# Two-layer graph network on one core: the bias behind the first residuals, another order at the start of the counting stage, and the first weight slice of layer two in halves

## The edit

On GpSimd the bias add stands behind the residuals of tiles 0 and 1. On ScalarE the activation that brings back the Exp table stands ahead of the first five copies of counts; the first split of the output weight stays ahead of group 1 of tile 2, and the other two pieces go behind the split of the transposed y, on VectorE too. VectorE's first signal on `sum_16`, two credits, is given at its start. TensorE counts group 4 of tile 1, after the last transposes of tile 0, ahead of the second half of tile 0's sum. The first slice of `wg` is split in two halves, which stand earlier in the lists of ScalarE and VectorE; the counts that are waited for shift by one. The branch for unusual edge lists gets the matching edits, which are left out.

```diff
+            pool.wait_ge(S["w_split"], KT - 1)
+            residual(0, 0, 0)
+            residual(1, 1, 0)
             pool.wait_ge(S["bias_in"], 16)
             G.tensor_scalar(bias_b[:], bias_b[:], 1.0, None, ALU.add).then_inc(S["bias_rdy"], 1)
-            pool.wait_ge(S["w_split"], KT - 1)
-            for t in range(AHEAD):
-                residual(t, t % 2, t // 2)
+            residual(2, 0, 1)
+            residual(3, 1, 1)
             more_constants()
...
 # ScalarE
+            def back_to_exp():
+                A.activation(ssq[0][:], eps[0:T, 0:1], ACT.Exp)
+            back_to_exp()
             for g in range(NG):
                 act.wait_ge(S["zero_used"], g + 1)
                 A.copy(adj0[...], counts_bank(g)).then_inc(S["zero_out"], 1)
-
-            def back_to_exp():
-                A.activation(ssq[0][:], eps[0:T, 0:1], ACT.Exp)
-            back_to_exp()
             messages(TILES - 1, 1, TILES // 2 - 1)
...
+            def split_first_half(h):
+                cut = slice(HALF * h, HALF * (h + 1))
+                act.wait_ge(S["wg_in"][ORDER[0]], 16)
+                A.copy(wg[ORDER[0]][:, 0, cut], wg_raw[ORDER[0]][:, cut]).then_inc(S["wg_hi_rdy"], 1)
...
                 evicted(2, 0)
-                split_wo()
+                split_wo_of(0)
                 evicted(2, 1)
                 y_split(*tile(0))
+                split_wo_of(1)
+                split_wo_rest()
                 turned(1, 0)
...
                 y_split(*tile(TILES - 2))
+                split_first_half(0)
                 norm2(0, 0)
                 turned(TILES - 1, 0)
                 turned(TILES - 1, 1)
                 elu(*last)
                 turned(TILES - 1, 2)
+                split_first_half(1)
                 y_split(*last, yT_hi2)
                 transposed2(0, 0, 0)
-                split_gat_weights(range(0, 1))
                 norm2(1, 1)
...
 # VectorE
+            dve.sem_inc(S["sum_16"], CREDIT)
...
-            dve.sem_inc(S["sum_16"], CREDIT)
...
             def split_gat_weights(ks):
                 for n, k in enumerate(ORDER[ks.start:ks.stop], ks.start):
-                    dve.wait_ge(S["wg_hi_rdy"], n + 1)
+                    dve.wait_ge(S["wg_hi_rdy"], n + 2)
...
+            def split_first_half(h):
+                cut, k = slice(HALF * h, HALF * (h + 1)), ORDER[0]
+                dve.wait_ge(S["wg_hi_rdy"], h + 1)
+                V.tensor_tensor(wg[k][:, 1, cut], wg_raw[k][:, cut], wg[k][:, 0, cut].bitcast(F32), ALU.subtract).then_inc(S["wg_rdy"], 1)
...
                 summed(*tile(1))
-                split_wo()
+                split_wo_of(0)
                 y_split(*tile(0))
+                split_wo_of(1)
+                split_wo_rest()
                 rows(3, 0)
...
                 y_split(*before)
+                split_first_half(0)
                 z_of(*last)
                 y_of(*last)
                 output_half(TILES - 2, 0, 0)
+                split_first_half(1)
                 y_split(*last, yT_hi2, yT_lo2)
                 output_half(TILES - 2, 0, 1)
-                split_gat_weights(range(0, 1))
                 transposed2(0, 0, 0)
...
 # TensorE
                     if t == 0:
-                        pe.wait_ge(S["wg_rdy"], n + 1)
+                        pe.wait_ge(S["wg_rdy"], n + 2)
...
                 counted(1, 3)
-                summed(1, some=range(half, TILES))(*tile(0))
                 turned(0, 2)
                 counted(1, 4)
+                summed(1, some=range(half, TILES))(*tile(0))
```

More of the change, by code:

```diff
@@ L618, in split_wo_of, with split_wo_rest @@
             def split_wo_of(n):
-                    act.wait_ge(S["wo_in"][n], 32)
-                    A.copy(wo_hi[:, n, :], wo_raw[:, n, :]).then_inc(S["wo_hi_rdy"], 1)
+                act.wait_ge(S["wo_in"][n], 32)
+                A.copy(wo_hi[:, n, :], wo_raw[:, n, :]).then_inc(S["wo_hi_rdy"], 1)
+            def split_wo_rest():
+                act.wait_ge(S["wo_in"][2], 48)
+                A.copy(wo_mix[:], wo_rest[:]).then_inc(S["wo_hi_rdy"], 1)
             def split_wo():
@@ L624, in split_wo @@
                 split_wo_of(1)
-                act.wait_ge(S["wo_in"][2], 48)
-                A.copy(wo_mix[:], wo_rest[:]).then_inc(S["wo_hi_rdy"], 1)
+                split_wo_rest()
             def counts_out(t, b, d, parts=range(3)):
@@ L795, in _ @@
                 transposed2(0, 0, 0)
-                split_gat_weights(range(0, 2))
+                split_first_half(0)
+                split_first_half(1)
+                split_gat_weights(range(1, 2))
                 transposed2(1, 1, 0)
@@ L1038, in summed, with split_wo_of, split_wo_rest @@
                 V.tensor_tensor(sum_16[:], adj_16[:, 0:TILES, mine], adj_16[:, TILES:BLOCKS, mine], ALU.add).then_inc(S["sum_16"], 1)
+            def split_wo_of(n):
+                dve.wait_ge(S["wo_hi_rdy"], n + 1)
+                V.tensor_tensor(wo_lo[:, n, :], wo_raw[:, n, :], wo_hi[:, n, :].bitcast(F32),
+                                ALU.subtract).then_inc(S["wo_split"], 1)
             def split_wo():
[L1041 to L1044, removed]
+                split_wo_of(0)
+                split_wo_of(1)
+                split_wo_rest()
+            def split_wo_rest():
                 dve.wait_ge(S["wo_hi_rdy"], 3)
```

## The computation

```python
# layer 0, relational convolution with a residual
h  = relu(layernorm(x))
n  = ln_weight * h * rsqrt(mean(h**2) + 1e-6)
z  = n @ W_root + bias
for r in range(2):
    w = (edge_type == r)
    z += segment_sum(n[src] @ W_rel[r] * w, dst) / maximum(segment_sum(w, dst), 1)
x  = x + h + elu(z) @ wo_weight
# layer 1, attention
g  = relu(layernorm(x)) @ W
al, ar = g @ a_l, g @ a_r
e  = exp(-leaky_relu(al[src] + ar[dst], 0.1))
o  = segment_sum(e * g[dst], src) / (segment_sum(e, src) + 1e-5)
x  = x + elu(o)
```

## The kernel as it stood

| | |
|---|---|
| median of 3 runs | 509.95 us (509.91 to 511.46) |
| the profiled execution | 512.07 us, span 510.3 us |
| TensorE matmuls | busy 490.9 us, 96% of the span |
| VectorE | 372.3 us, 73% |
| ScalarE | 227.5 us, 45% |
| GpSimd | 78.7 us, 15% |
| mean granted TensorE clock | 0.998 of full speed |

### One profiled run, no edit

One profiled execution on the slowest core, in us unless ns is written; L12 is line 12 of the kernel. 1 busy time (PEld: TensorE's weight loads), 2 busy tenths in 40 slices (PEclk: granted clock), 3 DMA queues, 4 the chain that ended last, 5 costly groups with the idle time before them and its releaser, 6 DMA issues.

```text
span 510.3 us, 7733 instructions
## 1 busy us (share of the span) xinstructions
PE 490.9 (96%) x2953; PEld 422.5 (83%) x2953; DVE 372.3 (73%) x635; ACT 227.5 (45%) x382; POOL 78.7 (15%) x81
## 2 busy tenths in 40 slices
PE   3998999999999999999999999999999999999995
PEld 2888999988899999998778888888887878878785
DVE  4846786599989999997965555556598878777634
ACT  5855444415866666668632222234233323323211
POOL 1092223200000000002000000000083333322400
PEclk9999999999999999999999999999999999999999
DMA  8964254413012335237921111100022232222211
GB/s 254 234 186 139 80 169 142 126 39 99 16 41 86 101 93 166 82 120 260 324 71 40 41 40 44 38 1 0 1 80 82 81 93 70 80 82 80 81 43 45
DMA packets 22187, 49.15 MB, mean 96 GB/s; under 512 B 4799, under 2 KB 10710, under 8 KB 22019
## 3 DMA queue, kind: packets, MB, share of 16 engines
q1 hardware_dynamic: 20879, 44.66, 29.5%
q0 software_dynamic: 1264, 3.93, 2.2%
HBM read 33.05 MB, written 16.85 MB: 98 GB/s over the span
## 4 chain that ended last, share of the span: by engine, by line
PE 78%; DVE 7%; issue 5%; DMA 4%; ACT 3%; POOL 1%; SPq 0%; ACTq 0%; DVEq 0%; POOLq 0%
PE ps L1330 9%; PE ps L1598 9%; PE ps L1600 9%; PE ps L1599 9%; PE ps L1495 7%; PE ps L1579 7%; PE ps L1580 7%; PE ps L1581 7%; PE ps L1399 4%; PE ps L1418 2%; PE ps L1551 2%; DMA xt<-xh_scratch 1%; DMA x_scratch<-xt 1%; PE ps L1553 1%; PE ps L1552 1%
## 5 line engine op out<-in xcount | busy, mean ns | idle before, releaser
L1598 PE MATMUL ps<-h_hi,att_hi 125*125 125x512 f32 (+1 forms) x190 | 73.6, 387 | 0.0
L1599 PE MATMUL ps<-h_lo,att_hi 125*125 125x512 f32 (+1 forms) x190 | 72.7, 382 | 0.0
L1600 PE MATMUL ps<-h_hi,att_lo 125*125 125x512 f32 (+1 forms) x190 | 72.6, 382 | 0.0
L1579 PE MATMUL ps<-wg,gT_hi 128*125 128x512 f32 x160 | 63.8, 399 | 0.6 <-DVE wg L1096 0.6
L1580 PE MATMUL ps<-wg,gT_hi 128*125 128x512 f32 x160 | 63.1, 394 | 0.0
L1581 PE MATMUL ps<-wg,gT_lo 128*125 128x512 f32 x160 | 63.1, 394 | 0.0
L1495 PE MATMUL ps<-msg_hi,adj_hi 125*125 125x288 f32 x180 | 50.3, 304 | 0.8 <-ACT adj_hi L612 0.8
L1495 PE MATMUL ps<-msg_lo,adj_hi 125*125 125x286 f32 x180 | 45.9, 295 | 0.0
L699 ACT ACTIVATE em<-ps,rinv 125x512 f32<-125x512 f32 (+1 forms) x21 | 14.0, 668 | 63.1 <-DVE hp L1201 63.1
L1600 PEld LDWEIGHTS ps<-h_hi,att_lo 125*125 125x125 f32 x190 | 35.3, 186 | 8.0
L1598 PEld LDWEIGHTS ps<-h_hi,att_hi 125*125 125x125 f32 x190 | 35.3, 186 | 7.8
(11 more groups left out here) (216 smaller groups left out, 1080.0 us busy)
## 6 DMA issues: line engine op xcount, KB each, us to landing
xt<-in_x SPq DMA_DIRECT2D x10, 448.0 KB
xh_scratch<-xt SPq DMA_DIRECT2D x10, 448.0 KB
xt<-xh_scratch SPq DMA_DIRECT2D x10, 448.0 KB
x_scratch<-xt SPq DMA_DIRECT2D x10, 448.0 KB
x1t<-x_scratch SPq DMA_DIRECT2D x10, 448.0 KB
xr<-x_scratch SPq DMA_DIRECT2D x10, 448.0 KB
out_x<-xr SPq DMA_DIRECT2D x19, 224.0 KB
wg_raw<-in_L_gnn_W POOLq DMA_DIRECT2D x7, 512.0 KB, 7.4
```

The source lines that it names most:

```text
L1579: M.matmul(to, hi, wg[k][:, 0, cut], start=n == 0, stop=False)
L1598: M.matmul(to, hi[:, s, :], h_hi[:, s, cut], start=s == 0, stop=False)
L1599: M.matmul(to, hi[:, s, :], h_lo[:, s, cut], start=False, stop=False)
L1600: return M.matmul(to, lo[:, s, :], h_hi[:, s, cut], start=False, stop=s == TILES - 1)
```

## Timing with the edit

Change in run time: -0.17%.

| | before | after |
|---|---|---|
| median of 20 runs each | 510.59 us (509.65 to 511.69) | 509.87 us (508.85 to 511.04) |
| the profiled execution | 512.07 us, span 510.3 us | 509.78 us, span 508.0 us |

The ratio is 0.9983, with a 95% interval from 0.9975 to 0.9990: 0.72 us less where 2.7 us were forecast. The kernel before came out at 510.59 us over twenty runs, 0.64 us above the median of the first three, so part of the distance to 507.2 us is the base and not the change. In a second comparison on the chip the changed kernel stood at 509.24 us (12 runs) and the kernel before at 510.74 (23 runs), ratio 0.9970 (0.9956 to 0.9984). The change makes the kernel faster by 0.1 to 0.4%.

What follows compares the result with a forecast made beforehand. TensorE was taken to bound the kernel, busy 96% of the span. The terms 1.4 + 1.9 - 0.6 = 2.7 us came off 509.95, giving 507.2 us, range 505.9 to 508.9.

Steps and rivals of the forecast that it cites:

- the wait for tile 4: Stage one: residuals ahead of the bias add bring tile 4's load earlier, so TensorE's wait of 1.42 us goes.
- the wait at tile 1's sum: Counting stage's opening: counting group 4 ahead of the half sum covers TensorE's 0.77 us wait for its copy.
- The 0.60 us wait for the summed counts: Counting stage's opening: the table load moved into idle time brings the sum some 0.7 us earlier, covering this wait.
- The 0.50 us wait of TensorE: Counting stage's opening: splitting the transposed y before the second output-weight piece covers this wait of 0.50 us.
- the 0.6 us that were taken back: Ahead of the first output product and next y: TensorE, arriving earlier, meets short new waits, about 0.6 us lost.
- The halves of the first weight slice: Layer two's first products: finishing slice 0 earlier only lengthens VectorE's wait for a transfer, so nothing is won.

## Review

### Why the prediction was wrong in size

The forecast was 2.7 us less, 507.2 us; measured were 0.72 us less, 509.87 against 510.59 us, and 1.50 us less in a second comparison (509.24 against 510.74). The direction was right. Two terms of the sum were too large, the wait for tile 4 and the wait at tile 1's sum, and the base lay 0.64 us higher than the three runs that the forecast started from (510.59 against 509.95).

**Main cause of the measured gain.** The one part that is in every trace is the counting stage's opening. From the first counting group to the transposes of y of the ninth tile TensorE took 121.44, 121.45 and 121.47 us in three executions with the old opening and 120.77, 120.75, 120.78 and 120.76 us in four with the new one (two of them the change as it is, one with the bias add put back in front, one with TensorE's order of old): 0.7 us, which is all of the 0.72 us and half of the 1.50. With the bias add put back in front and only the rest of the change kept, the kernel took 510.46 us against 511.03, ratio 0.9985 (0.9974 to 0.9996); twelve further runs of the unchanged code took 510.29 us in the same comparison, so it is the trace that shows that this part stands without the bias.

The part comes from ScalarE. Before, a table load of 1.28 us began at 121.41 behind the last copy of counts, and the last messages could start only at 122.81, although their products ended near 122.0. After, the load stands at 108.47 in time that ScalarE had to spare, and the messages follow their products at 120.11. VectorE waits for these messages; before, then after:

```profile
122.81 0.72 ACT L555 ACTIVATE msg_hi<-ps,stats 125x572 fp32r<-125x572 f32 x1
123.57 0.52 DVE L944 SCALAR_TENSOR_TENSOR root<-ps,stats,bias_b 125x286 f32<-125x286 f32 x1 [1.27 <-ACT msg_hi L555]
...
120.88 0.52 DVE L959 SCALAR_TENSOR_TENSOR root<-ps,stats,bias_b 125x286 f32<-125x286 f32 x1 [0.52 <-ACT msg_hi L557]
```

Its wait falls from 1.27 to 0.52 us, by 0.75 us; its sum of the counts and the one-hot rows behind it come as much earlier against TensorE, whose stretch to the first transposed sum falls from 15.88 to 15.13 us. The earlier signal on the summed counts was not tried apart from the load. Before, ScalarE's first copy of a new counting group waited 0.58 us for that signal and started at 124.30; that is behind the messages, and the sum that TensorE waited for hung on the messages and not on this copy. So the load's place is read from the rows as the cause, and no run moved it alone.

The Trainium skill, "ScalarE: Activation LUTs", section "What ACT_TABLE_LOAD costs", gives about 1283 ns for the load and about 1380 ns more for a drain. This trace agrees with the first (1.28 us) and shows no drain of that size: the copy ahead ends at 121.39, the load starts at 121.41, and the messages begin at 122.81. The measurement decides: 1.4 us in all.

**The step that the load of tile 4 would always cost 1.42 us.** The forecast took the bias add to hold back the residual, store and reload of a tile buffer, and booked TensorE's whole wait ahead of tile 4's transposes. The mechanism was right: with the bias add ahead, the load of tile 4 is issued at 30.85 to 31.20 us, with it behind at 27.77 to 28.99. With the bias behind, the wait was absent in all five traces, and VectorE no longer waited for the load ahead of tile 4's statistics. But the size was taken from one execution. With the bias ahead the wait was 1.42 us in one, 0.66 in a second and nothing in a third, which had the rest of the change. It is the difference of two arrivals. Between the start of tile 2's products and tile 4's transposes TensorE needs 9.53 us if nothing holds it; the stretch was 11.12, 10.37 and 9.53 us, so the cost was 1.59, 0.84 and 0 us, 0.8 us in the mean where 1.4 was booked. The path of tile 4 was 1 us longer in the first (12.07 us from the end of the bias add to the statistics, against 11.07 in the second and 11.05 in the third), and in the third TensorE itself came 0.7 us later. It was the load that was late: SyncE issued it 3.16, 3.14 and 3.15 us behind the first store, and from there to the statistics it took 6.51, 5.54 and 5.51 us. The row of before for the issues of the loads of tiles 4 and 5:

```profile
31.02 4.16 SPq L292 DMA_DIRECT2D xt<-in_x  x4
```

From the start of the statistics to the transposes 8.58 and 8.59 us passed in the two traces with the wait. By that, as an estimate, tile 4 was ready only 0.24 us before TensorE in the third, and 0.85 us or more before it in the five with the bias behind: those are clear of the wait, and the third missed it by chance.

The warning stood in the numbers of before: the profiled execution took 512.07 us, 2.1 us above the median of the same kernel, and a wait that its trace shows may be what made it long. What the bias is worth in the times stays open. With it moved alone the kernel took 509.89 us against 510.29 for the unchanged code in the same comparison, 0.4 us (intervals of either ratio 0.0014 wide to each side); the change with TensorE's order of old took 509.85 against 510.46 with the bias put back, 0.6 us. Beyond the opening's 0.7, next to nothing is left in the comparison of twenty runs and 0.8 us in the second.

The Trainium skill, "DMA: Bandwidth & Descriptors", section "Latency and other measured facts", gives 0.2 us on average and 2 us at high load for an access to HBM. That the load of tile 4 varies by 1 us between executions is of that order; no run here shows why it was late.

**The step that counting group 4, taken earlier, would cover the 0.77 us wait.** It covered nothing. The profile named ScalarE's copy of group 4 as the releaser of TensorE's wait ahead of tile 1's sum. Rows of before:

```profile
131.20 0.59 ACT L612 CAST adj_hi<-ps 125x500 fp32r<-125x500 f32 x1
...
131.77 0.52 DVE L1056 SCALAR_TENSOR_TENSOR zb<-ps,deg,root 125x286 f32<-125x286 f32 x1
```

The copy had ended at 131.79, 0.6 us ahead of TensorE's start at 132.39; VectorE's first z operation, which reads tile 0's sum out of PSUM, ended at 132.29. TensorE writes tile 1's sum into the bank that z reads, and z stood in VectorE's list behind four groups of one-hot rows. The wait was 0.73 us with group 4 counted early and 0.78 us with it counted late. With z one group of rows earlier, the stretch ahead of it fell from 6.17 to 5.62 us, and the copy ended last; half a microsecond of that was still there at the ninth tile's transposes of y (120.26 us from the first counting group, against 120.75). Booking 0.77 us without checking that the named releaser ended just before the wait did was the error.

**The steps that held.** The 0.60 us wait for the summed counts went. It was worth 0.75 us, because without it TensorE also starts the transposes before the products ahead have ended (at 123.54, these end at 123.70). The 0.50 us wait of TensorE for VectorE's split of the transposed y went as well, and the 0.6 us that were taken back for the postponed output-weight pieces came: the stretch between the first two y transposes was 9.60 us against 9.55, so that part is worth nothing. In the trace of the change the weight load of a counting group waits 0.23 us for ScalarE at 137.75 and that of the next y transpose 0.30 us for VectorE at 142.52. The halves of the first weight slice brought nothing that shows, as forecast, though no run left them out alone. VectorE's wait for the transfer was 0.82, 0.52 and 0.46 us without them and 1.55 to 2.38 us with them; TensorE's wait for the eighth slice was 0.60, 0.29 and 0.23 us without and 0.41 to 0.74 us with; and the stretch from the ninth tile's y transposes to the attention products was 132.07 to 132.41 us without the halves and 131.95 to 132.78 with them.

With the sizes that the traces show, the sum is 0.75 for the messages, less 0.1 for the output weights, plus 0.8 for the bias as a mean of three: 1.45 us. That is close to the 1.50 of the second comparison (interval 0.82 to 2.25) and just outside the interval of the twenty runs (0.51 to 1.28). The bias's share came out anywhere from 0 to 1.59 us in single executions; whether that is what sets the two comparisons apart stays open.

### What to carry to other kernels

Before a wait is booked, look up when the named releaser ended: here the true ones ended 0.05 to 0.10 us ahead of TensorE's start and the false one 0.6 us ahead. If the distance is large, look for another engine whose instruction ended right there, above all the last reader of the bank that is written. Take a wait on a transfer from more than one execution before it is booked in full, and all the more when the profiled execution lies 2 us above the median. A table load belongs where its engine waits anyway, ahead of a loop that another engine paces.

### What was not expected of the hardware

The same code gives TensorE's stretches to within 0.03 us wherever only engines wait for one another (15.12 to 15.13, 6.16 to 6.17, 9.53 to 9.54 us), while stretches with a transfer in them vary by about 1 us (11.07 and 12.07 us for the same residual, store and load; 131.95 to 132.78 us up to the attention products; 25.70 to 26.93 us from the first transposes to tile 2's products). So a change of 0.1% in the time, lost among 12 runs, can be read to a few hundredths of a microsecond from two traces, if marks of one engine are subtracted and no transfer ends between them.
